# Batch-norm sums taken from the layers' inputs, the skip pass's addition on VectorE, and chain steps first in a beat

## What was changed

In the SAGE layers the sum of outputs is no longer taken from the output rows (but for the edge rows of the last layer). ScalarE's dense lift adds up its inputs with `accum_out`, VectorE adds the means `s_y` in layers 0 and 1 (`count_y`), and the batch norm multiplies these sums by the weights. GpSimd's `total_d` is gone. VectorE's chain steps move ahead of the dense and edge outputs, and ScalarE's means move to behind the first dense lift. In the skip pass VectorE adds the skip rows (`add_x`), TensorE only transposes, and statistics and normalisation read the sum in SBUF. In the later norm pipeline `residual(n - 11, OUT)` stands ahead of a `leak`.

```diff
 # SAGE layer, GpSimd
-                    def total_d(q):
-                        pool.wait_ge(d_row.h, d_row.at(q + 1))
-                        pool.tensor_tensor(acc_p[0:m], acc_p[0:m], outd[0:m, q % DR, :, 0:D], ALU.add).then_inc(d_summed.h, 1)
...
 # ScalarE
                     def lift_d(q):
...
-                        lift_bn(s_ht[:, q % 2, :], T_D[:, :], first).then_inc(d_lifted.h, 1)
+                        if first:
+                            ins = act.activation(o, i, ACT.Identity, accum_out=x_sum[:, q:q + 1])
+                        else:
+                            ins = act.activation(o, i, ACT.Relu, bias=bn_col[:, 1:2], scale=bn_col[:, 0:1],
+                                                 accum_out=x_sum[:, q:q + 1])
+                        ins.then_inc(d_lifted.h, 1)
...
                         if live(2 * n - 3):
                             square_d(2 * n - 3)
+                        if 0 <= b < NB:
+                            mean(b)
                         if live(2 * n + 1):
                             lift_d(2 * n + 1)
                         if live(2 * n - 2):
                             square_d(2 * n - 2)
                         if 0 <= b - 3 < NB:
                             square(b - 3)
-                        if 0 <= b < NB:
-                            mean(b)
...
 # VectorE: count, count_d, count_y
-                        gather_sum(acc_s[:, 0:n], "as", eo[:, b % OR, 0:n, 0:D], ALU.add)
+                        if l == 2:
+                            gather_sum(acc_s[:, 0:n], "as", eo[:, b % OR, 0:n, 0:D], ALU.add)
                         gather_sum(acc_q[:, 0:n], "aq", s_sqe[:, b % 2, 0:n], ALU.add)
                         if first:
-                            gather_sum(acc_s[:, 0:n], "as", s_zg[:, b % 3, 0:n], ALU.subtract)
...
+                    def count_y(b):
+                        n = width(b)
+                        dve.wait_ge(n_mean.h, n_mean.at(b + 1))
+                        if b:
+                            dve.wait_ge(n_ysum.h, n_ysum.at(b))
+                        dve.tensor_tensor(acc_s[:, 0:n], acc_s[:, 0:n], s_y[:, b % 2, 0:n], ALU.add).then_inc(n_ysum.h, 1)
...
                     def count_d(q):
-                        if first:
-                            gather_sum(acc_s[0:m], "as", outd[0:m, q % DR, :, 0:D], ALU.add)
...
 # VectorE's beat
-                        if live(2 * n - 1):
-                            take_d(2 * n - 1)
                         if not first and 0 <= b < NB:
                             rectify(b)
-                        if 0 <= b - 2 < NB:
-                            take(b - 2)
                         if 0 <= b < NB:
                             for c in range(GT * b, GT * b + GT):
                                 step(c)
                                 if c:
                                     close(c - 1)
...
+                        if live(2 * n - 1):
+                            take_d(2 * n - 1)
+                        if 0 <= b - 2 < NB:
+                            take(b - 2)
                         if live(2 * n):
                             take_d(2 * n)
                         for q in (2 * n - 3, 2 * n - 2):
                             if live(q):
                                 count_d(q)
+                        if l < 2 and 0 <= b - 1 < NB:
+                            count_y(b - 1)
...
 # batch norm: the output sum from the input sums
+                    pe.wait_ge(d2p.h, d2p.at(2))
+                    mm = pe.matmul(bank[3][:, 0:1], sage_r[:, l, :], sums[:, 5:6], start=True, stop=l == 2)
+                    if l < 2:
+                        mm = pe.matmul(bank[3][:, 0:1], sage_l[:, l, :], sums[:, 6:7], start=False, stop=True)
...
 # skip pass
-                        pe.matmul(o, ident[:, :], xin[:, u % ZR, q % 2 * GT:q % 2 * GT + GT, :].rearrange("p j d -> p (j d)"),
-                                  start=True, stop=False)
                         for j in range(GT):
-                            mm = pe.matmul(o[:, j * D:(j + 1) * D], ht[:, q % 2, j * D:(j + 1) * D], ident[:, :],
-                                           start=False, stop=j == GT - 1)
+                            mm = pe.transpose(o[:, j * D:(j + 1) * D], ht[:, q % 2, j * D:(j + 1) * D], ident[:, :])
...
                     def norm(q):
-                        act.wait_ge(k_dve.h, k_dve.at(q + 1))
+                        act.wait_ge(k_fac.h, k_fac.at(u + 1))
...
+                    def add_x(q):
+                        dve.wait_ge(k_sum.h, k_sum.at(q + 1))
...
+                        dve.tensor_tensor(ub[:, q % 4], total[q % 4].rearrange("p (j d) -> p j d", j=GT), x4, ALU.add)\
+                           .then_inc(k_add.h, 1)
...
 # norm pipeline
+                        if has(n - 11):
+                            residual(n - 11, OUT)
                         if has(n - 10):
                             leak(n - 10, 3)
...
-                            residual(n - 11, OUT)
```

More of the change, by code:

```diff
@@ L228, in gnn @@
         acc_q = sg("acc_q", [P, GT, D])
-        acc_p = sg("acc_p", [P, GT, D])
+        x_sum = sg("x_sum", [P, NGD])
+        inv_last = sg("inv_last", [P, COLP])
         s_rows = sg("s_rows", [P, RING * (D + 1)])
@@ L257, in gnn @@
         d_put = [sem(f"d_put{k}") for k in range(DR)]
-        d_turned, d_lifted, d_mult, d_row, d_squared, d_summed, d_sq_in, d_masked = (
-            sem(n) for n in ("d_turned", "d_lifted", "d_mult", "d_row", "d_squared", "d_summed", "d_sq_in", "d_masked"))
-        n_used, n_state, n_mean, n_turned, n_lifted, n_own_t, n_own_l, n_mult, n_row, n_row_g, n_squared, n_counted, n_slot, n_zero = (
+        d_turned, d_lifted, d_mult, d_row, d_squared, d_sq_in, d_masked = (
+            sem(n) for n in ("d_turned", "d_lifted", "d_mult", "d_row", "d_squared", "d_sq_in", "d_masked"))
+        n_used, n_state, n_mean, n_turned, n_lifted, n_own_t, n_own_l, n_mult, n_row, n_row_g, n_squared, n_counted, n_slot, n_ysum = (
             sem(n) for n in ("n_used", "n_state", "n_mean", "n_turned", "n_lifted", "n_own_t", "n_own_l", "n_mult", "n_row",
-                             "n_row_g", "n_squared", "n_counted", "n_slot", "n_zero"))
+                             "n_row_g", "n_squared", "n_counted", "n_slot", "n_ysum"))
         n_put = [sem(f"n_put{k}") for k in range(OR)]
@@ L366, in index_masks @@
                                      fx[:, 7:8])
+            dve.tensor_tensor(inv_last[:, 0:COLS], inv_cnt[:, :], lastm[:, :], ALU.mult)
             dve.tensor_copy(lrow[:, 0:1], sl_all[:, COLS - 1:COLS])
@@ L386, in chain_counts @@
             go(dve.reciprocal(inv_cnt_fix[:, :], inv_cnt_fix[:, :]))
+            go(dve.tensor_tensor(inv_last[:, COLS:COLP], inv_cnt_fix[:, :], has_fix[:, :], ALU.mult))
         def sage_layer(l):
@@ L448, in _ @@
                         pool.wait_ge(ld_idx.h, ld_idx.at(IDX))
[L449 to L457, removed]
+                    for b in range(NB):
                         if first and b == CB:
@@ L653, in lift_d @@
                             act.wait_ge(d_mult.h, d_mult.at(q - 1))
-                        lift_bn(s_ht[:, q % 2, :], T_D[:, :], first).then_inc(d_lifted.h, 1)
+                        m = parts(q // 2)
+                        o = s_ht[:, q % 2, :].rearrange("p (j n) -> p j n", j=GT)[:, :, 0:m]
+                        i = T_D[:, :].rearrange("p (j n) -> p j n", j=GT)[:, :, 0:m]
+                        if first:
[4 more added lines that the diff above has]
+                        ins.then_inc(d_lifted.h, 1)
                     def square_d(q):
@@ L689, in lift_own @@
                             act.wait_ge(n_mult.h, n_mult.at(b - 1))
-                        lift_bn(s_ot[:, b % 2, 0:n * D], T_O[:, 0:n * D], first).then_inc(n_own_l.h, 1)
+                        if first:
+                            ins = act.copy(s_ot[:, b % 2, 0:n * D], T_O[:, 0:n * D])
+                        else:
+                            ins = act.activation(s_ot[:, b % 2, 0:n * D], T_O[:, 0:n * D], ACT.Relu, bias=bn_col[:, 1:2],
+                                                 scale=bn_col[:, 0:1])
+                        ins.then_inc(n_own_l.h, 1)
                     def square(b):
@@ L900, in _ @@
                     go(dve.tensor_tensor(fixt[:, :], T_Y[:, 0:D], fixv[:, :], ALU.add))
-                    dve.tensor_scalar(s_y[:, NB % 2, 0, :], fixt[:, :], inv_cnt_fix[:, 0:1], None, ALU.mult)\
+                    if l < 2:
+                        dve.wait_ge(n_ysum.h, n_ysum.at(NB - 1))
+                    dve.tensor_scalar(s_y[:, NB % 2, 0, :], fixt[:, :], inv_last[:, COLS:COLP], None, ALU.mult)\
                        .then_inc(n_mean.h, 1)
+                    if l < 2:
+                        count_y(NB)
                     take(NB)
@@ L912, in sage_layer @@
                     own_put[k].base += 16 * ((NK + 1 - k) // 2)
-            for s in (d_turned, d_lifted, d_mult, d_row, d_squared, d_summed, d_sq_in):
```

(84 more changed lines are left out.)

40 lines of the change are left out of this document (14 added, 26 removed).

## The program it belongs to

```python
def _sage_bn_relu(x, src, dst, Wl, Wr, b, gamma, beta):
    agg = segment_sum(x[src], dst, num_segments=N)
    deg = segment_sum(ones_like(dst), dst, num_segments=N)
    mean_nbr = agg / maximum(deg, 1.0)[:, None]
    h = mean_nbr @ Wl + x @ Wr + b
    mu, var = mean(h, axis=0), var(h, axis=0)
    h = gamma * (h - mu) * rsqrt(var + EPS) + beta
    return relu(h)

x = layernorm(x + sage(x))          # three such layers, then the skip pass
x = layernorm(x + mean_layer(x))
x = layernorm(x + attention_layer(x))
x = layernorm(x + five_gat_layers(x))
```

## Where the time went without the edit

| what | value |
|---|---|
| time, median of 3 runs | 13352.21 us (13351.34 to 13357.03) |
| profiled execution, its own time | 13364.99 us |
| its span in the profile | 13362.6 us |
| TensorE (PE) busy | 8693.3 us, 65% |
| VectorE (DVE) busy | 9108.5 us, 68% |
| ScalarE (ACT) busy | 6493.5 us, 49% |
| GpSimd (POOL) busy | 7112.5 us, 53% |
| 2000 to 2500 us (SAGE layer 1): PE, DVE, ACT, POOL busy | 340.81, 412.45, 252.70, 323.92 us; granted clock 0.80 |
| 4500 to 5000 us (skip pass): PE, DVE, ACT, POOL busy | 386.62, 297.22, 305.77, 0.00 us; granted clock 1.00; DMA busy 0.83 |

### Profiler output for the unedited kernel

One profiled execution on the slowest core, in us unless ns is written; L12 is line 12 of the kernel. 1 busy time (PEld: TensorE's weight loads), 2 busy tenths in 40 slices (PEclk: granted clock), 3 DMA queues, 4 the chain that ended last, 5 costly groups with the idle time before them and its releaser, 6 DMA issues. The chain is left out here.

```text
span 13362.6 us, 184949 instructions
## 1 busy us (share of the span) xinstructions
PE 8693.3 (65%) x49289; PEld 6642.5 (50%) x49289; DVE 9108.5 (68%) x29960; ACT 6493.5 (49%) x15432; POOL 7112.5 (53%) x6481
## 2 busy tenths in 40 slices
PE   5663046666667778999999978556644656565830
PEld 5663036656665556777777755334422334333410
DVE  7885248878886557777777756466666878687930
ACT  4442025544555666666666656444444544353333
POOL 7775776646660003233322245477476757575757
PEclk9987567877888999999999999888877888797755
DMA  5653245545446873444444444333255656465632
GB/s 177 190 184 107 86 138 162 164 136 164 161 161 192 263 256 136 153 154 156 155 154 153 148 134 146 102 98 104 83 178 162 182 148 184 142 184 146 184 106 81
DMA packets 1073916, 2042.83 MB, mean 153 GB/s; under 512 B 179271, under 2 KB 338343, under 8 KB 1069183
## 3 DMA queue, kind: packets, MB, share of 16 engines
q1 hardware_dynamic: 891148, 1679.54, 38.0%
q0 software_dynamic: 175680, 347.00, 10.3%
q10 hardware_dynamic: 6066, 4.48, 0.1%
HBM read 1063.76 MB, written 982.31 MB: 153 GB/s over the span
## 5 line engine op out<-in xcount | busy, mean ns | idle before, releaser
L2555 POOL DMA_INDIRECT grows<-gat_tab,new_i x1568 | 1705.3, 1088 | 828.9 <-issue 505.8
L1567 POOL TENSOR_TENSOR res<-y,norm_rows 128x512 f32<-128x512 f32 x196 | 248.5, 1268 | 1605.1 <-ACT y L1759 1605.1
L2060 POOL DMA_INDIRECT grows<-tab_y,new_i x784 | 754.6, 963 | 525.5 <-issue 219.8
L2655 PE MATMUL pair<-turn_w,h_b 128*128 128x130 f32 x3144 | 507.5, 311 | 656.7 <-DVE h_b L2834 581.9
L1801 DVE SCALAR_TENSOR_TENSOR hl<-wt 128x512 f32<-128x512 f32 x588 | 524.8, 893 | 585.1 <-ACT wt L1735 585.1
L1759 ACT ACTIVATE y<-uo,mvs 128x128 f32<-128x128 f32 x1568 | 646.9, 485 | 551.6 <-DVE mvs L1869 551.5
L444 POOL TENSOR_TENSOR acc_p<-acc_p,s_out 128x512 f32<-128x512 f32 x392 | 593.1, 1513 | 522.8 <-DVE s_out L847 516.8
L1567 POOL TENSOR_TENSOR res<-yin,norm_rows 128x512 f32<-128x512 f32 x196 | 332.6, 1697 | 999.9 <-DMA yin<-tab_y 997.0
L565 PE MATMUL bank<-sage_r,s_ht 128*128 128x128 f32 x4704 | 688.0, 293 | 249.6 <-DVE s_out L847 123.4
L575 PE MATMUL bank<-ident,s_y 128*128 128x128 f32 x1179 | 271.7, 372 | 887.9 <-ACT s_y L669 886.5
L2655 PEld LDWEIGHTS pair<-turn_w,h_b 128*128 128x128 f32 x3144 | 436.3, 214 | 732.8 <-DVE h_b L2834 636.2
(11 more groups left out here) (501 smaller groups left out, 30477.4 us busy)
## 6 DMA issues: line engine op xcount, KB each, us to landing
gat_tab<-rows_o SPq DMA_DIRECT2D x776, 260.0 KB, 2.6
gat_tab<-eo SPq DMA_DIRECT2D x392, 260.0 KB, 2.7
spare<-gat_tab SPq DMA_DIRECT2D x392, 260.0 KB, 3.6
sage_tab<-s_out SPq DMA_DIRECT2D x388, 256.0 KB
spare<-own_x SPq DMA_DIRECT2D x294, 256.0 KB
zin<-sage_tab SPq DMA_DIRECT2D x146, 512.0 KB, 4.4
tab_y<-sk_yo SPq DMA_DIRECT2D x146, 512.0 KB, 6.9
tab_y<-y SPq DMA_DIRECT2D x194, 260.0 KB, 2.3
```

What stands on the lines that cost most here:

```text
L1567: pool.tensor_tensor(res[k][:, q % RES[k]], a, bc(b, GT), ALU.add).then_inc(d_res[k].h, 1)
L2060: pool.indirect_dma_start(out=arow[:, c % ring, :], out_offset=None, in_=src_tab[:, :], in_offset=bass.IndirectOffsetOnAxis(ap=new_i[:, c: ...
L2555: pool.indirect_dma_start(out=grows[:, c % ring, :], out_offset=None, in_=tab[:, :], in_offset=bass.IndirectOffsetOnAxis(ap=new_i[:, c:c + ...
L2655: mm = pe.matmul(pair[0][:, at:at + W], h_b[:, b % 4, j * D:(j + 1) * D], turn_w[:, L, :], start=True, stop=True)
```

## Timing with the edit

Faster: a run takes 4.4% less time than it did.

The kernel after the change takes 12758.53 us (12754.44 to 12783.7) against 13351.77 us before on the same chips: a ratio of 0.9562, 95% interval 0.9545 to 0.9578, or 593 us less. The forecast was 12840 us.

A forecast was written before the change was run, and what follows sets the result against it. VectorE was taken to set the pace in SAGE layers 1 and 2, GpSimd's gathers in layer 0; 13352 - 430 - 10 - 85 + 12 gave about 12840 us, 8 times in 10 between 12680 and 13040.

The forecast's parts named there:

- 1.3 us in each of 196 beats: SAGE layers 1 and 2: without GpSimd's adds, VectorE's adds of squares and chain steps shorten by 1.3 us a beat.
- the wait: SAGE layers 1 and 2: moved chain steps fill most of VectorE's 1.6 us wait for TensorE, gaining 0.9 us a beat.
- the way to the other side: SAGE layers: later dense outputs make TensorE's second dense product wait; with clock 0.80 and slower skip pass, 13400 us; slower 0.02.
- the 430 forecast: SAGE layers 1 and 2 together: a beat falls from 11.3 to about 9.1 us, 2 x 98 beats x 2.2 us.
- GpSimd's gathers as a fixed pace: SAGE layer 0: VectorE loses three adds in a beat, but GpSimd's gathers are the limit; 10 us gained.
- the forecast was 85 us: Skip pass: a unit goes from 6.0 to about 5.4 us, 148 x 0.6, counted as 85 us.
- ScalarE's shorter wait: Skip pass: ScalarE's 234.0 us wait for VectorE's scaled column ends, since it now waits for the factors alone.
- TensorE's relief: Skip pass: TensorE loses 215.0 us of work in 100 units.
- The 12 us: Batch norms: their longer chain of small steps gives back about 12 us.

## Looking back

### Why the prediction came out close, and which of its steps failed

The prediction gave 12840 us, 512 us less than before; the kernel took 12758.53 us, 593 us less. That the total came close was in part luck: SAGE layers 1 and 2 fell 130 us short of the forecast, layer 0 gave 67 us more than it, and a stage that was left out gave 140 us.

The main cause of the gain is that GpSimd no longer adds up dense output rows while VectorE works in SAGE layers 1 and 2. The prediction took it as 1.3 us in each of 196 beats, 255 us (a beat is two dense groups and one edge group). With these additions alone left out of the kernel before, the time fell by 241 us, 119 in layer 1 and 116 in layer 2, and VectorE's additions of squares went from 1104 to 716 ns. This step was right. Orders of time of layer 1 show it, first of the kernel before, VectorE and then GpSimd:

```profile
2305.27 0.69 DVE L802 TENSOR_TENSOR s_eo<-pair,lastm 128x512 f32<-128x512 f32 x1
2305.87 0.78 DVE L769 SCALAR_TENSOR_TENSOR s_state<-s_state,same,s_rows 128x128 f32<-128x128 f32 x1
...
2306.84 0.34 DVE L769 SCALAR_TENSOR_TENSOR s_state<-s_state,same,s_rows 128x128 f32<-128x128 f32 x1
...
2309.01 2.36 DVE L808 TENSOR_TENSOR acc_q<-acc_q,s_sqd 128x512 f32<-128x512 f32 x2
```

```profile
2304.83 1.66 POOL L444 TENSOR_TENSOR acc_p<-acc_p,s_out 128x512 f32<-128x512 f32 x1 [0.86 <-DVE s_out L847]
2309.16 1.66 POOL L444 TENSOR_TENSOR acc_p<-acc_p,s_out 128x512 f32<-128x512 f32 x1 [2.67 <-DVE s_out L847]
```

And VectorE in the kernel after:

```profile
2301.14 1.52 DVE L806 TENSOR_TENSOR acc_q<-acc_q,s_sqd 128x512 f32<-128x512 f32 x2
2302.89 0.69 DVE L828 TENSOR_TENSOR acc_s<-acc_s,s_y 128x512 f32<-128x512 f32 x1 [0.22 <-DVE acc_q L806]
```

Two additions of squares take 2.36 us while GpSimd adds, and 1.52 us without it; the chain step that starts during a GpSimd addition takes 0.78 us and a later one 0.34. The Trainium skill's page "SBUF — State Buffer" (section "SBUF: two separate sides") says that VectorE and GpSimd share a pair of SBUF ports as an exclusive lock, and that a VectorE instruction with two SBUF inputs takes it against a GpSimd one that reads SBUF. By that rule the additions and the chain steps, with two inputs in SBUF, are held up, and an output with one input in PSUM is not; the trace agrees, as the edge output at 2305.27 us ran in the middle of GpSimd's addition and took 0.69 us.

The step that failed in layers 1 and 2 was the wait. The prediction said that the chain steps, moved ahead, fill VectorE's wait for TensorE ahead of its dense outputs, which would fall from 1.6 to about 0.7 us in a beat, for 0.9 us x 196 = 176 us. Measured, it was still 1.4 us in both layers (97.2 us in 69 beats, 96.7 us in 70), and a beat took 10.2 and 10.0 us and not 9.1. With the outputs put back ahead of the chain steps, and ScalarE's means at the end of its beat, the kernel was slower by 106 us, but only 62 us of that lay in these two layers. Of these 62 us, the stretches in which dense groups run had only 25 (layer 1 lost 2 us by the new order, layer 2 gained 27); the other 37 came from the beats with edge groups alone at the end of the two layers, where the steps did fill a wait, that of the edge output (20.3 us with the old order and 4.7 us with the new, in layer 1). The wait for the dense product has moved: it now stands before the second dense output, whose product TensorE may not begin until VectorE, late behind the chain steps, has emptied the bank of the first. TensorE's wait for that output rose from 27.2 us in 62 beats, as the kernel before has it from 2100 to 2800 us, to 221.8 us in 69:

```profile
L565 PE MATMUL bank<-sage_r,s_ht 128*128 128x128 f32 x984 | 141.5, 289 | 27.2 <-DVE s_out L847 27.2
```

The prediction named this loop as the way to the other side and priced it too low in its own sum. Both layers together gave 300 us of the 430 forecast.

In layer 0 the prediction took GpSimd's gathers as a fixed pace and counted 10 us; 77 us came. The gathers are not a fixed cost: with three of VectorE's additions in a beat left out of the kernel before, they went from 1112 and 1106 to 1035 and 1027 ns and the layer lost 42 us. In the kernel after the last gather starts 43 us earlier than before, and the time from there to VectorE's last chain state fell from 87 to 53 us, which makes up the 77 us; with the old order of the beat that time was 113 us and the layer 44 us longer.

In the skip pass the forecast was 85 us (by its own factors, 148 units x 0.6 us, it is 89) and 82 came. The prediction named two means for it. ScalarE's shorter wait is shown: with the wait for VectorE's scaled column put back alone the stage lost 38 of the 82 us. The wait did not end, as the prediction said, but fell from 2.3 to 1.6 us in a unit, and now ends with the factors (80.6 us of 147.5) or the store of earlier rows (66.8 us). TensorE's relief was counted as 2.15 us in a unit, the products with the identity; TensorE was busy 4.6 us in a unit before and 3.4 us after, 1.2 us less, with a granted clock of 1.00 before and 0.63 after. How much of the other 44 us is due to it was not tried, so that the total fits is no proof of its parts.

The norm pipeline was left out of the sum, and it gave 140 us. The diff moved one addition of a residual there, and the prediction passed it over. The waits of that stage would have told: 0.85 us in each slot of 13.8 us, for exactly the instruction that the diff moved, x 196 slots = 167 us at most. With that instruction alone put back the kernel took 12894.03 us, 136 us more.

The 12 us that the prediction gave to the batch norms' longer chain were too many. From VectorE's last edge addition to the scale it took 9.4 us before and 10.3 us after in layer 1, and 8.5 and 9.0 us in layer 2; in layer 0 the time from the last chain state to the scale is 194 us in both.

The parts come to 241 (GpSimd's additions), 136 (the residual) and 106 us (the orders), each from a run of its own, with 82 us for the skip pass and 33 us for layer 0 with the old order (1402.7 to 1369.5 us), both read from the stages: 598 us against 593. No large part is missing by this sum. Open is why the new order gained 27 us in layer 2 while its dense groups ran and nothing in layer 1.

### What to carry to other kernels

Go through a diff hunk by hunk and ask the waits of the stage in which each acts, even of a moved line in a stage that the change seems not to be about: where one engine is near full, its own wait for a PSUM bank that another engine still has to read is the whole gain. When an order is changed to fill a wait, follow the bank around the loop, for the wait may come back one instruction later, and read the end of a stage by itself, where fewer kinds of work are left. And an engine that only helps, here GpSimd with additions off the critical path, can cost more than it takes over, when both work from SBUF.

### What the runs showed of the hardware

The granted clock of TensorE fell from 1.00 to 0.63 of full rate in the skip pass, between its levels of 2.4 and 1.2 GHz, after its products with the identity were taken away and transposes alone were left: it had been busy 386.62 of 500 us and was busy 316.13. The same transpose of incoming rows rose from 273 to 385 ns in the mean, and the stage was 82 us shorter all the same. A ScalarE instruction that adds up its output brings a second one, a read of the accumulator, of 192 ns in the median, 0.4 us in each beat; in the SAGE layers ScalarE had room for it, busy 393.98 of 700 us in layer 1. GpSimd's issue of an indirect gather was no constant either: in the same stretch of layer 0 of four kernels it took from 1021 to 1112 ns on average, the longest where VectorE had most additions to do. Its median over the layer was 944 to 947 ns in the same four kernels, so a part of the gathers raises the mean: one beside several of VectorE's additions in a row took 2.02 us, and one beside an output read from PSUM 0.94 us.
